# Row transposes of a block step moved behind the first fill, with boundary, sums, look-ups and last result reordered

## The edit

TensorE: both row transposes (attT) now stand behind fill(0, 2) and ahead of fill(1, 2). ScalarE: it copies both transposes before it empties the first fill's bank, and in odd steps does the first softmax exponentials ahead of emptying fill 5. VectorE: the end of a step (the rests of both transposes, then the sigma that was between them) is a function of its own, which at the boundary runs at the top of the loop body; in odd steps the first row maximum stands ahead of the last attention products, in even steps behind both last applications. SyncE and GpSimd: the indices of the next turn are loaded once the last hit of the turn is done, and the sums' buffer is cleared behind the first hit. The last block's second result is computed, activated and stored in two halves, the second half in bank tr1.

```diff
@@ -304,10 +304,10 @@
                 sp.wait_ge(vb_done, n * 2 * NB)
                 sp.wait_ge(beta_done, n)
                 load_beta(n)
+                sp.wait_ge(hit_done, n * LUT)
+                indices_in(n)
                 sp.wait_ge(acc_done, n * (LUT + 1))
                 sp.dma_start(looked_f[:, bass.ds((n - 1) * LW, LW)], w_acc[:, :]).then_inc(looked_out, 16)
-                sp.wait_ge(looked_out, n * 16)
-                indices_in(n)
             sp.wait_ge(acc_done, NHP * (LUT + 1))
             sp.dma_start(looked_f[:, (NHP - 1) * LW:NW], w_acc[:, :]).then_inc(looked_out, 16)
 
...
@@ -323,18 +323,21 @@
                     for k in range(NP):
                         sp.dma_start(x_in[:, i * NP + k, :], rows(x, t, i, k)).then_inc(x2_loaded, 16)
 
-            def store(t):
-                for i in range(QB):
+            def store(t, last=False):
+                for i in range(1 if last else QB):
                     sp.wait_ge(y_done, t * QB + i + 1)
                     for k in range(NP):
                         sp.dma_start(rows(out, t, i, k), g_out[:, i, k, :]).then_inc(stored, 16)
+                for k in range(NP if last else 0):
+                    sp.wait_ge(y_done, t * QB + 1 + k + 1)
+                    sp.dma_start(rows(out, t, 1, k), g_out[:, 1, k, :]).then_inc(stored, 16)
 
             load_x(0)
             with sp.Fori(0, NB - 1) as t:
                 store(t)
                 sp.wait_ge(stored, 16 * TPB * (t + 1))
                 load_x(t + 1)
-            store(NB - 1)
+            store(NB - 1, last=True)
             sp.wait_ge(stored, 16 * TPB * NB)
 
 
...
@@ -368,14 +371,18 @@
                 nc.gpsimd.tensor_tensor(w_lo[:, i, :], w_raw[:, i, :], w_hi[:, i, :].bitcast(fp32), ALU.subtract)\
                   .then_inc(w_lo_done, 1)
 
-            def look_up(n, k):
+            def look_up(n, k, first_turn=False):
 
                 if k == 0:
                     pool.wait_ge(idx_now_in, n * 16 + 16)
+                    nc.gpsimd.tensor_tensor(spare[:, 0:1].bitcast(i32), idx_now[:, 0:1], idx_now[:, 0:1], ALU.subtract)
+                nc.gpsimd.tensor_scalar(hit[:, k % 2, :], idx_now[:, :], float(k), lut_bc[:, k:k + 1],
+                                        ALU.is_equal, ALU.mult).then_inc(hit_done, 1)
+                if k == 0:
+                    if not first_turn:
+                        pool.wait_ge(looked_out, n * 16)
                     nc.gpsimd.tensor_tensor(w_acc[:, :].bitcast(i32), idx_now[:, :], idx_now[:, :], ALU.subtract)\
                         .then_inc(acc_done, 1)
-                nc.gpsimd.tensor_scalar(hit[:, k % 2, :], idx_now[:, :], float(k), lut_bc[:, k:k + 1],
-                                        ALU.is_equal, ALU.mult).then_inc(hit_done, 1)
 
                 pool.wait_ge(acc_done, n * (LUT + 1) + k + 1)
                 pool.wait_ge(hit_done, n * LUT + k + 1)
...
@@ -664,15 +671,18 @@
                         wo_store(hp * NP + t // 2 - 1, hp, t // 2 - 1, sx[0])
                     else:
                         wo_store(hp * NP - 1, hp - 1, NP - 1, sx[0])
+                if front and t % 2:
+                    softmax_exp(u + 1, 0)
                 fill(5)
                 if swap:
                     split_hi(hp + 1, V_)
                 if front:
-                    softmax_exp(u + 1, 0)
+                    if t % 2 == 0:
+                        softmax_exp(u + 1, 0)
                     attT(0)
+                    attT(1)
                     if front2:
                         fill_out(u + 2, 0, False)
-                    attT(1)
                 else:
                     for h in range(HU):
                         attT(h)
...
@@ -709,13 +719,16 @@
             act.wait_ge(wo_out, NHP * NP + 1)
             copy(spare[:, 2:3], eps_t[:, :]).then_inc(act_over, 1)
 
-            def result(t):
-                for i in range(2):
+            def result(t, last=False):
+                for i in range(1 if last else 2):
                     act.wait_ge(down_done, t * 2 + i + 1)
                     if i == 0:
                         act.wait_ge(x2_loaded, 16 * TPB * (t + 1))
                     nc.scalar.activation(g_out[:, i], cb[i][:, :].rearrange("p (c d) -> p c d", d=D), ACT.Silu)\
                         .then_inc(g_done, 1)
+                for k in range(NP if last else 0):
+                    act.wait_ge(down_done, t * 2 + 1 + k + 1)
+                    nc.scalar.activation(g_out[:, 1, k, :], (cb[1], tr[1])[k][:, 0:D], ACT.Silu).then_inc(g_done, 1)
 
             def rest(t):
                 for j in range(2, NJ):
...
@@ -916,13 +929,6 @@
                     dve.wait_ge(pv_read, 4 * u + 2 * h + 2)
                     nc.vector.tensor_tensor(att[:, h, 1:3], att[:, h, 1:3], att_mem[:, h], ALU.add).then_inc(att_done, 1)
 
-                def attT_rest(h):
-
-                    dve.wait_ge(attT_hi_out, 2 * u + h + 1)
-                    nc.vector.tensor_tensor(runs(attT_lo[:, :, :], t, h), in_runs(tr[h]),
-                                            runs(attT_hi[:, :, :].bitcast(fp32), t, h), ALU.subtract)\
-                        .then_inc(attT_out, 1)
-
                 def other(fills):
                     if not front:
                         weights_rest(fills)
@@ -935,9 +941,9 @@
                     sigma(w, 1 - par, 1)
                 other((1, 2))
                 applied(1)
-                other((3,))
                 pv(0, 0)
                 mem_add(1)
+                other((3,))
                 if front:
                     sigma(w, 1 - par, 2)
                 other((4,))
@@ -946,26 +952,41 @@
                 mem_add(2)
                 if front:
                     sigma(w, 1 - par, 3)
+                with_wo = t % 2 == 0
+                if front and not with_wo:
+                    softmax_max(w, 0)
                 other((5,))
                 pv(1, 0)
                 pv(1, 1)
 
                 for h in range(HU):
                     att_sum(h)
-                with_wo = t % 2 == 0
-                for h in range(HU):
                     applied_last(h)
-                    if front and h == (1 if with_wo else 0):
-                        softmax_max(w, 0)
+                if front and with_wo:
+                    softmax_max(w, 0)
                 if front:
                     softmax_max(w, 1)
+            def step_end(hp, t, last=False):
+                u = hp * NB + t
+                par = t % 2
+                front = not (last and t == NB - 1)
+                w = u + 1
+
+                def attT_rest(h):
+
+                    dve.wait_ge(attT_hi_out, 2 * u + h + 1)
+                    nc.vector.tensor_tensor(runs(attT_lo[:, :, :], t, h), in_runs(tr[h]),
+                                            runs(attT_hi[:, :, :].bitcast(fp32), t, h), ALU.subtract)\
+                        .then_inc(attT_out, 1)
+
                 for h in range(HU):
                     attT_rest(h)
-                    if h == 0 and not (last and t >= NB - 2):
+                    if h == 1 and not (last and t >= NB - 2):
                         sigma(w + 1, par, 0)
                     if not front:
                         hidden(0, h)
-                other(range(NFT_GU, NFT))
+                if not front:
+                    weights_rest(range(NFT_GU, NFT))
 
             sigma(0, 0, 0, first=True)
             normalise(1)
...
@@ -990,22 +1011,33 @@
             sigma(1, 1, 0)
             step(0, 0, first=True)
             with dve.Fori(0, NHP - 1) as hp:
+                step_end(hp, 0)
                 for t in range(1, NB):
                     step(hp, t)
+                    step_end(hp, t)
                 step(hp + 1, 0)
+            step_end(NHP - 1, 0, last=True)
             for t in range(1, NB):
                 step(NHP - 1, t, last=True)
+                step_end(NHP - 1, t, last=True)
             dve.wait_ge(attT_out, 2 + 2 * NHP * NB)
             nc.vector.memset(spare[:, 5:6], 0.0).then_inc(dve_over, 1)
 
-            def result(t):
+            def result(t, last=False):
                 dve.wait_ge(x2_loaded, 16 * TPB * (t + 1))
-                for i in range(QB):
+                for i in range(1 if last else QB):
...
                     dve.wait_ge(g_done, t * QB + i + 3)
                     nc.vector.tensor_tensor(g_out[:, i:i + 1], attn_out[:, bass.ds(t * QB + i, 1)], g_out[:, i:i + 1],
                                             ALU.mult).then_inc(sg_done, 1)
                     dve.wait_ge(sg_done, t * 2 + i + 1)
                     nc.vector.tensor_tensor(g_out[:, i], g_out[:, i], x_in[:, 2 * i:2 * i + 2, :], ALU.add)\
+                      .then_inc(y_done, 1)
+                for k in range(NP if last else 0):
+                    dve.wait_ge(g_done, t * QB + 1 + k + 3)
+                    nc.vector.tensor_tensor(g_out[:, 1, k], attn_out[:, t * QB + 1, k], g_out[:, 1, k], ALU.mult)\
+                      .then_inc(sg_done, 1)
```

(20 more changed lines are left out.)

## The computation

```python
xn = layernorm(x)
q, k, v = xn @ Wq, xn @ Wk, xn @ Wv          # per head, cut into 4 segments of 64
for each segment:
    att_dot = softmax(mask(q k^T / scale)) @ v
    att_mem = sigma(q) @ mem / (sigma(q) @ z)          # sigma = elu + 1
    delta = v - sigma(k) @ mem / (sigma(k) @ z)
    mem, z = mem + sigma(k)^T @ delta, z + sum(sigma(k))
    out = (beta * att_mem + (1 - beta) * att_dot) @ Wo
g = silu((silu(xn @ gate^T) * (xn @ up^T)) @ down^T)   # gate, up, down = lut[indices]
result = x + out * g
```

## Where the time went without the edit

| what | value |
|---|---|
| median of the runs | 878.1 us (876.57 to 1611.48) |
| profiled execution | 875.49 us, span 873.7 us, granted TensorE clock 0.997 of full speed |
| busy: TensorE, VectorE, ScalarE, GpSimd | 95%, 67%, 59%, 76% |
| TensorE busy, 378 to 470 us (one turn of 92 us) | 89.07 us |
| chain that ended last | TensorE 62%, VectorE 18%, issue 9%, ScalarE 6%, GpSimd 3% |
| GpSimd waits for the load of idx_now | 35.5 us, 7 times |
| after the last matmul: silu (ScalarE, 128x512), multiply, add (VectorE) | 0.60, 0.69, 0.69 us, from 868.21 us on |

### One profiled run, no edit

The page is one execution under the profiler, slowest core; times in us unless marked ns, Lnnn a source line. Parts: engine busy times, 40 slices in busy tenths (PEclk is TensorE's granted clock), DMA queues, the critical chain, the costliest instruction groups (busy, mean ns, idle before and its releaser), DMA issues.

```text
span 873.7 us, 20552 instructions
## 1 busy us (share of the span) xinstructions
PE 829.1 (95%) x6592; PEld 738.1 (84%) x6592; DVE 584.8 (67%) x1670; ACT 519.3 (59%) x1349; POOL 665.4 (76%) x602
## 2 busy tenths in 40 slices
PE   7899999999999999999999999999999989899997
PEld 4777888898879897988888888888898878799997
DVE  8886776767776777676766777676767766733332
ACT  5777665656565756676666656565666555633332
POOL 5999979977897879787978798869977899423323
PEclk9999999999999999999999999999999999999999
DMA  7400010000100010001000100010000000001112
GB/s 243 140 2 2 7 63 2 1 6 13 50 1 5 1 62 1 0 6 62 2 0 6 62 1 0 6 54 8 0 6 13 13 2 1 14 26 29 40 40 61
DMA packets 20987, 22.94 MB, mean 26 GB/s; under 512 B 1888, under 2 KB 18624, under 8 KB 20928
## 3 DMA queue, kind: packets, MB, share of 16 engines
q1 hardware_dynamic: 20928, 22.33, 8.0%
HBM read 15.76 MB, written 2.11 MB: 20 GB/s over the span
## 4 chain that ended last, share of the span: by engine, by line
PE 62%; DVE 18%; issue 9%; ACT 6%; POOL 3%; DVEq 1%; DMA 0%; ACTq 0%; POOLq 0%
PE pj L1028 8%; PE pj L1030 8%; PE pj L1029 8%; PE cb L1203 5%; PE sx L1028 4%; PE sx L1029 4%; PE sx L1030 4%; PE cb L1215 3%; PE tr L1264 3%; DVE att L909 3%; ACT att_mem L622 2%; DVE delta L887 2%; DVE mem L872 2%; PE sx L1086 2%; DVE sig L823 2%
## 5 line engine op out<-in xcount | busy, mean ns | idle before, releaser
L377 POOL TENSOR_SCALAR hit<-idx_now,small 128x544 f32<-128x544 int32 x128 | 275.5, 2153 | 9.4
L383 POOL TENSOR_TENSOR w_acc<-w_acc,hit 128x272 f32<-128x272 f32 x256 | 200.0, 802 | 13.2
L622 ACT ACTIVATE att_mem<-cb,small 64x128 f32<-64x128 f32 x256 | 92.7, 362 | 51.0 <-DVE small L880 44.8
L1028 PE MATMUL pj<-xT_hi,w_hi 128*128 128x512 f32 x254 | 110.9, 437 | 0.1
L887 DVE SCALAR_TENSOR_TENSOR delta<-cb,small,vb 64x128 f32<-64x128 f32 x256 | 89.8, 351 | 25.6 <-ACT att_mem L622 12.2
L1029 PE MATMUL pj<-xT_lo,w_hi 128*128 128x512 f32 x254 | 100.3, 395 | 0.0
L1030 PE MATMUL pj<-xT_hi,w_lo 128*128 128x512 f32 x254 | 100.1, 394 | 0.0
L483 ACT ACTIVATE v<-pj 128x512 f32<-128x512 f32 x64 | 38.0, 596 | 97.3 <-PE pj L1030 96.7
L476 POOL TENSOR_TENSOR hT_lo<-h_f,hT_hi 128x512 fp32r<-128x512 f32 x24 | 32.4, 1356 | 77.3 <-ACT hT_hi L483 77.3
L1215 PE MATMUL cb<-mem,sig 128*128 128x129 f32 x512 | 78.3, 290 | 11.5 <-DVE mem L872 10.8
L1215 PEld LDWEIGHTS cb<-mem,sig 128*128 128x128 f32 x512 | 64.7, 192 | 28.7 <-DVE mem L872 16.0
(11 more groups left out here) (155 smaller groups left out, 2382.2 us busy)
## 6 DMA issues: line engine op xcount, KB each, us to landing
idx_now<-looked SPq DMA_DIRECT2D x8, 272.0 KB, 2.4
looked<-w_acc SPq DMA_DIRECT2D x8, 272.0 KB, 2.4
xn<-in_L_attn_x SPq DMA_DIRECT2D x4, 512.0 KB, 6.3
w_raw<-in_L_attn_Wk SPq DMA_DIRECT2D x8, 256.0 KB, 2.9
w_raw<-in_L_attn_Wq SPq DMA_DIRECT2D x8, 256.0 KB, 3.2
w_raw<-in_L_attn_Wv SPq DMA_DIRECT2D x8, 256.0 KB, 3.6
xn<-in_L_attn_Wo SPq DMA_DIRECT2D x1, 2048.0 KB, 8.3
x_in<-in_L_attn_x SPq DMA_DIRECT2D x16, 128.0 KB, 2.6
```

The lines of the kernel that those rows point to most:

```text
L377: nc.gpsimd.tensor_scalar(hit[:, k % 2, :], idx_now[:, :], float(k), lut_bc[:, k:k + 1], ALU.is_equal, ALU.mult).then_inc(hit_done, 1)
L383: done = nc.gpsimd.tensor_tensor(w_acc[:, cols], w_acc[:, cols], hit[:, k % 2, cols], ALU.add)
L622: nc.scalar.activation(att_mem[to, h, seg - 1, :], cb[h][rows, b * V1:b * V1 + DK], ACT.Copy, scale=r_den[rows, h, b:b + 1])\
L1028: mm(out_, a_hi, b_hi, start=first, stop=False)
```

## Expected

TensorE, busy 95% of the span, was taken as the bound, so only its gaps could be won. With the transposes cancelling, boundary, index load and split result sum to 9.5 us off 878.1, about 869 us, 8 in 10 between 861 and 875.

## Timing with the edit

The kernel now needs 1.2% less time.

The changed kernel takes 865.59 us (median of 6 runs, 864.98 to 870.01); the kernel before took 877.22 us (median of 6). The ratio is 0.9881, with a 95% interval of 0.9856 to 0.9907. The profiled execution took 865.76 us with a span of 864.0 us, at a granted TensorE clock of 0.998. One run of before, at 1611.48 us, lies far from all others, and the ratio leaves it out. The medians differ by 11.6 us with that run and by 11.0 us without it (876.57 us); the ratio, of means, makes it 10.4 us.

A forecast was written before the change was run, and what follows sets the result against it.

The forecast's parts named there:

- four parts: Whole kernel: transposes' order cancelling, 6 against 6 us; boundary 6 us; index load's gap 2.64 us; split last result 1 us.
- Both transposes behind the first fill: Block steps: odd ones gain 0.4 of 0.8 us, 15 even ones lose 0.4 us at the third fill; cancels, 6 against 6.
- The boundary: Loop boundary: TensorE's 0.8 us wait for VectorE's memory sum goes, seven or eight times, the branch falling into another wait; 6 us.
- The earlier index load: Last turn: loading indices before the last sum clears a 2.64 us gap ahead of an update, which ends with GpSimd's late values.
- The split last result: Kernel's end: splitting the last result saves half of a tail of 0.60, 0.69 and 0.69 us, 1 us.
- The way to a slower kernel: All 31 steps: late bank release slides ScalarE's queue, each loses 1 us; about 885 us; chance of over 2% slower 0.02.

## Review

### Why the prediction was right, and where its steps were not

The forecast was 869 us with a range of 861 to 875, and the kernel takes 865.6. The total and the direction held. Its way there, a sum of four parts that each stand by themselves, did not, and that the sum came so near is in part luck: the 6 us that it gave to the boundary alone are about what the boundary and the transposes give together.

**The main cause.** About half of the gain of some 10 us is that of a pair. In the block step behind the loop boundary TensorE waited for VectorE at two places: at the first application of the memory, 0.79 to 1.12 us in each of six turns, and at the first row transpose, 0.80 us (this second wait stood in every odd step). Moving only VectorE's end of a step across the loop boundary left 876.12 us, nothing won: VectorE had a lead of 0.82 us at its last memory sum and of 0.02 us at its last application, because a small sigma took 0.87 us in place of 0.28 and two sums 1.40 in place of 1.19 while GpSimd's two-input operations ran. So TensorE, 0.8 us early at the transpose, waited 1.59 us there in place of 0.80. Moving only the transposes left 876.84 us: the odd steps won 0.4 us each, the even ones gave back 0.26 and 0.37. The two together gave 871.06 us, a ratio of 0.9941, about 5 us, and a turn of the middle as short as with the full change. The rest is the earlier load of the indices, 3.3 us in the last turn, and the split last result, 1.4 us. With the boundary put back in the otherwise changed kernel the time was 873.96 us, a ratio of 0.999 where the full change has 0.9881. That is nearly the whole gain and more than the pair gives, as a turn of the middle then takes 92.6 us, against 91.1 with the full change and 91.9 before it.

**Both transposes behind the first fill: said to win and lose the same, about 6 us.** That is what they did alone: the odd steps won 0.4 us, as forecast, and the even ones lost 0.26 and 0.37 us where 0.4 was forecast. In company they are worth about 4 us: with their order alone put back the kernel took 869.0 us. The mechanism forecast for the loss, ScalarE empties the first fill's bank only behind both copies and the third fill waits, is in the trace: that fill starts 0.83 us into the step after the boundary where it started 0.58 us into it. In the changed kernel its size was 0.17 to 0.25 us per even step and not 0.4; one reason is that the forecast took 1.24 us for two copies that ScalarE does in 1.09. What held odd steps was not this bank alone. VectorE's last application of the attention rows starts 18.1 us after the start of the step, and TensorE waits for it in one place or another; with the row maximum put back the wait only moved from the second score to between the transposes, and the kernel took 866.33 us.

**The boundary: said to give 0.8 us seven or eight times, 6 us.** This is the step that failed. The wait was there in six turns, 5.4 us of the 10.8 us that the forecast started from, and moving the boundary alone won none of it. In the full change it is worth 1.5 us per turn (the step behind it takes 20.18 us, and 21.70 with the boundary put back). TensorE's own waits are 0.87 and 0.42 us of that in the run with the boundary put back; behind them stands VectorE running late into GpSimd: its sigma operation of 0.55 us took 1.03 us when it started 0.14 us behind the start of GpSimd's sums, and the next one 0.98 us in place of 0.42. The Trainium skill, in "SBUF — State Buffer", section "SBUF: two separate sides", states that a VectorE operation with two SBUF inputs and a GpSimd operation that reads SBUF exclude each other: the one that starts first holds the shared ports for its whole length. For the sums this trace nearly agrees: one lasts 0.8 us, and of the 0.66 us that were left of it the sigma lost 0.48. For GpSimd's comparison of 2.15 us it does not, and here the measurement decides. A sigma that began 1.56 us behind the comparison's start took its usual 0.55 us; only those that began early in it were held up, as in this place of the changed kernel's timeline:

```profile
397.73 2.10 POOL L379 TENSOR_SCALAR hit<-idx_now,small 128x544 f32<-128x544 int32 x1
398.05 0.80 DVE L834 SCALAR_TENSOR_TENSOR sig_k<-e_x,r_x 128x384 f32<-128x384 f32 x1 [0.34 <-DVE beta_1m L821]
```

There 0.32 us behind the start cost 0.25 us; the twelve sigmas of this size that began 0.24 to 0.32 us behind it took 0.80 to 0.88 us, and the 28 that began 0.53 us or more behind it 0.55 to 0.59. So the comparison held VectorE up for its first 0.57 us, an estimate from these rows (0.32 plus 0.80 less 0.55), and not for 2.1.

**The earlier index load: said to clear one gap of 2.64 us.** The mechanism is right and the size too small. The index wait of GpSimd fell from 35.5 to 5.4 us over seven turns, and it hardly showed in the middle turns (0.17 us each), where GpSimd now waits for its values instead (27.5 us for ScalarE's copy of them, 10.3 before). In the last turn the step behind the boundary fell from 24.93 to 20.50 us; with the look-ups' order alone put back it was 24.00, and the kernel took 870.55 us, a ratio of 0.9947 against 0.9881. The last turn does five look-ups ahead of its values where the others do three, and GpSimd works there without a pause, so GpSimd bounds it.

**The split last result: said to give 1 us.** From the start of the last matmul to the end of the span it was 5.80 us and is 4.35, 1.4 us; the silu, multiply and add behind the last matmul are 0.38, 0.43 and 0.43 us where they were 0.60, 0.69 and 0.69, half of the gain. The other half, 0.7 us, lies between the end of the add and the end of the span, 3.4 us before and 2.7 now, which the forecast left out. This part was read from the traces alone and not tried by itself.

**The way to a slower kernel**, ScalarE's whole queue sliding until each step loses 1 us, didn't come. The step ahead of the boundary grew by 0.45 us, the most that any step of the middle gave back.

**What the first turn gave.** Nothing: the kernel's first five steps took 114.06 us and take 115.79 in the profiled execution, and TensorE waits 3.23 us there for GpSimd's values where it waited 1.00. In the traces of the eight other changed kernels these five steps took 113.9 to 114.9 us, also where the first turn holds all but one part of the change. Why this execution is longer there is not shown.

### What to carry to other kernels

Before two waits of the busiest engine are added up as gains, follow the engine that they wait for from the first to the second: where its lead is used up on the way (here 0.82 us became 0.02), removing the first wait only makes the second longer, and the pair has to go together. Try each part both alone in the old kernel and taken out of the new one; where the two answers differ, here 0 and 9.5 us, the parts belong together. And put a loop's branch where that engine waits anyway: in these traces a late start also shifted it under another engine's work.

### What the runs showed that I had not expected

- A VectorE operation can lose more to a neighbour than to its own lateness: 0.55 us became 1.03 under GpSimd's two-input sums, and 0.28 us became 0.87. Under GpSimd's comparison of 2.1 us it lost time only when it began in the first half microsecond or so.
- With the boundary moved alone, VectorE's lead of 0.82 us at the last memory sum was down to 0.02 us at the end of the same step, with GpSimd's operations over two of its own.
- GpSimd waited 30 us less for its indices, and the kernel gained by it almost only in the last turn, in which GpSimd has no other pause.
